# Attention heads regrouped by four stack transfers and the kernel's beginning reordered, in a fused decoder layer

**Profiler page.** How to read it: one execution, slowest core, us unless ns; L and a number is a source line. 1 busy time by engine, 2 the same in 40 slices (tenths; PEclk the granted TensorE clock), 3 DMA queues, 4 the chain that set the end, 5 groups by cost and what they waited for, 6 DMA issues and landing times. The chain is left out here.

```text
span 1298.0 us, 33415 instructions
## 1 busy us (share of the span) xinstructions
PE 1148.5 (88%) x10020; PEld 816.5 (63%) x10082; DVE 1002.2 (77%) x3160; ACT 881.2 (68%) x1821; POOL 953.9 (73%) x1048
## 2 busy tenths in 40 slices
PE   4779999999999999999766799999999999999985
PEld 3566776766767776677534566666666666666652
DVE  4467877777787777787659588898888888888972
ACT  4477877777787777778737266666667666666654
POOL 1157766766776676767743699999999999999972
PEclk9879999999999999999675899999999999999996
DMA  6244655555445555444455434444444444344400
GB/s 197 74 154 122 208 180 175 174 184 157 138 159 177 177 175 185 157 136 144 164 195 181 125 123 130 134 137 137 137 137 128 126 118 127 130 131 135 130 26 25
DMA packets 87840, 186.57 MB, mean 144 GB/s; under 512 B 12176, under 2 KB 28816, under 8 KB 87760
## 3 DMA queue, kind: packets, MB, share of 16 engines
q1 hardware_dynamic: 86896, 185.02, 44.7%
q10 hardware_dynamic: 864, 0.66, 0.2%
HBM read 105.86 MB, written 54.61 MB: 124 GB/s over the span
## 5 line engine op out<-in xcount | busy, mean ns | idle before, releaser
L625 ACT ACTIVATE prob<-masked,negmax 128x128 f32<-128x128 f32 (+1 forms) x512 | 206.4, 454 | 68.1 <-DVE negmax L754 66.5
L754 DVE CUSTOM_DVE_ANT_0 masked<-s_ps,mask_f 128x128 f32<-128x128 f32 (+1 forms) x512 | 161.1, 351 | 34.7 <-issue 27.7
L997 PE MATMUL y_ps<-kv,toep 128*128 128x288 f16 x640 | 184.8, 289 | 1.4 <-DVE prod L1333 1.4
L998 PE MATMUL y_ps<-kv,toep 128*128 128x288 f16 x640 | 184.4, 288 | 0.0
L999 PE MATMUL y_ps<-kv,toep 128*128 128x288 f16 x640 | 184.3, 288 | 0.0
L388 POOL TENSOR_TENSOR kv_f<-c_in 128x1024 f32<-128x1024 f32 x64 | 143.8, 2247 | 38.8 <-DMA c_in<-in_ctxr 38.8
L760 DVE TENSOR_TENSOR pT_lo<-t_ps,pT_hi 128x384 f16<-128x384 f32 x256 | 140.8, 550 | 40.5 <-ACT pT_hi L633 40.3
L1053 PE MATMUL f_ps<-w1T,xiT 128*128 128x512 bf16 (+1 forms) x736 | 168.5, 364 | 2.7 <-ACT xiT L1174 0.9
L1232 POOL TENSOR_TENSOR tree<-prod 128x512 f32<-128x512 f32 x128 | 163.1, 1274 | 1.3 <-DVE prod L1333 1.3
L1181 ACT ACTIVATE silu<-gate,sx 128x512 f32<-128x512 f32 (+1 forms) x96 | 66.0, 688 | 139.8 <-DVE gate L1387 139.8
L395 POOL TENSOR_TENSOR kv_s<-kv_f,kv_s 128x1152 f16<-128x1152 f32 x64 | 152.2, 2379 | 4.2 <-ACT kv_s L639 3.9
(11 more groups left out here) (156 smaller groups left out, 3532.6 us busy)
## 6 DMA issues: line engine op xcount, KB each, us to landing
kv_pairs<-kv_s SPq DMA_DIRECT2D x64, 576.0 KB, 3.9
kv<-kv_pairs SPq DMA_DIRECT2D x32, 1152.0 KB, 8.0
c_in<-in_ctxr SPq DMA_DIRECT2D x64, 192.0 KB, 3.5
x_in<-in_x SPq DMA_DIRECT2D x16, 512.0 KB, 6.5
q_st<-q_hi SPq DMA_DIRECT2D x128, 64.0 KB, 2.0
k_st<-k_hi SPq DMA_DIRECT2D x128, 64.0 KB, 2.0
x_res<-in_x SPq DMA_DIRECT2D x16, 512.0 KB, 6.8
x_after_attention<-x_out SPq DMA_DIRECT2D x16, 512.0 KB, 5.4
```

The lines of the kernel that those rows point to most:

```text
L625: ins = nc.scalar.activation(prob[h % 2][:, at:at + w], masked[h % 2][:, at:at + w], ACT.Exp, bias=negmax[:, h % 2, t:t + 1], scale=-1.0)
L754: ins = nc.vector.tensor_tensor_reduce(masked[h % 2][:, at:at + w], s_ps[h % 2][:, at:at + w], mask_f[:, S - w:S], -1.0, FAR, ALU.add, ALU ...
L997: nc.tensor.matmul(dst, toep[p][:, 0, taps], c[:, 0, m], start=mt == 0, stop=False)
L998: nc.tensor.matmul(dst, toep[p][:, 0, taps], c[:, 1, m], start=False, stop=False)
```

**Timings so far.**

- median of 3 runs: 1299.46 us (1297.61 to 1300.56)
- the profiled execution's own time: 1299.82 us
- its span in the profile: 1298.0 us
- PE (TensorE matmul) busy: 1148.5 us, 88%
- DVE (VectorE) busy: 1002.2 us, 77%
- ACT (ScalarE) busy: 881.2 us, 68%
- POOL (GpSimd) busy: 953.9 us, 73%
- first scores matmul, last scores matmul: 51.7 us, 650.6 us

**Reference program.**

```python
q = (x @ q_w.T + q_b).reshape(b, s, H, HD).transpose(0, 2, 1, 3)   # x is the layer norm of the input
k = (x @ k_w.T + k_b).reshape(b, s, H, HD).transpose(0, 2, 1, 3)
v = (x @ v_w.T + v_b).reshape(b, s, H, HD).transpose(0, 2, 1, 3)
scores = jnp.einsum('bhqd,bhkd->bhqk', q, k) * SCALE               # causal mask, then softmax
out = jnp.einsum('bhqk,bhkd->bhqd', attn, v)
return out.transpose(0, 2, 1, 3).reshape(b, s, H * HD) @ o_w.T + o_b
...
x = x + attention(layernorm(x))
x = x + long_convolution(ctx, ctx, layernorm(x))      # products of pairs of ctx rows, Toeplitz matmuls
x = x + quantised_ffn(layernorm(x))
```

**Change tried.** The head loop goes by stack position: head number h is now position j = h // 4 of tile t = h % 4, so four consecutive heads read one stack. The attention output, its bias and the values matmul index heads accordingly; the value bias is two instructions for one. There are four stack semaphores, one for each j, each counting six transfers, and TensorE waits for one ahead of heads 0, 4, 8 and 12. q and k halves get two buffers each, and ScalarE no longer waits for the stack before writing them. SyncE issues stacks 0 and 1, then a ctx load and a pair store, then stack 2, a ctx load, stack 3, a pair store. At the beginning the query scale goes into the split of its weights (one VectorE pass fewer), VectorE instead of ScalarE normalises batch 0, the key and value weights are split among the first jobs, TensorE waits for query and key weights separately, V of batch 1 becomes part of round 0, and the output weights are split in round 0.

```diff
 JOBS0 = ([("X", m, 0, 0, 0) for m in range(TT)] + [("QK", m, 0, 0, 0) for m in range(DT)]
-         + [("V", m, 0, 0, 0) for m in range(TT)] + [("X", m, 1, 0, 0) for m in range(TT)]
-         + [("V", m, 1, 0, 0) for m in range(TT)])
+         + [("V", m, 0, 0, 0) for m in range(TT)] + [("X", m, 1, 0, 0) for m in range(TT)])
+W_SCALE = (SCALE, 1.0, UP, UP)
...
-    return [j for j in ROUND if not isinstance(i, int) or 0 <= i + j[2] < B and (i, j[0]) != (0, "V")]
+    return [j for j in ROUND if not isinstance(i, int) or 0 <= i + j[2] < B]
...
-    q_hi, q_lo = sb("q_hi", [P, DT, S], F16), sb("q_lo", [P, DT, S], F16)
-    k_hi, k_lo = sb("k_hi", [P, DT, S], F16), sb("k_lo", [P, DT, S], F16)
+    q_hi, q_lo, k_hi, k_lo = ([sb(f"{n}{p}", [P, DT, S], F16) for p in range(2)] for n in ("q_hi", "q_lo", "k_hi", "k_lo"))
...
-    stacked = sem("stacked")
+    stacked = [sem(f"stacked{j}") for j in range(HPT)]
...
+    heads = lambda row, g: row.rearrange("p (t j c) -> p t j c", t=DT, j=HPT)[:, :, g]
...
+    def stack_parts(p, j):
+        rows = slice(HD * j, HD * j + HD)
+        for r, (q, k) in enumerate(((q_hi, k_hi), (q_hi, k_lo), (q_lo, k_hi))):
+            yield q_st[p][HD * r:HD * r + HD, j], q[p][rows]
+            yield k_st[p][HD * r:HD * r + HD, j], k[p][rows]
...
                 alone(sp, started)
-                sp.wait_ge(g_free, before)
-                for dst, src in stack_parts(p):
-                    sp.dma_start(dst, src).then_inc(stacked, 16)
+                reached(sp, stacked[j], i * (6 * 16))
+                for dst, src in stack_parts(p, j):
+                    sp.dma_start(dst, src).then_inc(stacked[j], 16)
...
-                    stack(i + 1, 1 - p, jobs_before(i) + k)
+                    sp.wait_ge(g_free, jobs_before(i) + k)
+                    stack(i + 1, 1 - p, 0)
+                    stack(i + 1, 1 - p, 1)
                 load_ctx(i, 3)
                 store_pairs(i, 0)
+                if has(jobs, "QK"):
+                    stack(i + 1, 1 - p, 2)
                 if not last:
                     load_ctx(i + 1, 0)
+                if has(jobs, "QK"):
+                    stack(i + 1, 1 - p, 3)
                 store_pairs(i, 1)
...
-                a = att[p][:, :, g * P:(g + 1) * P]
-                nc.gpsimd.tensor_tensor(a, a, bv_b[:, None, g * P:(g + 1) * P].broadcast_to([P, TT, P]),
-                                        ALU.add).then_inc(attb_done, 1)
+                for t in range(TT):
+                    a = heads(att[p][:, t, :], g)
+                    ins = nc.gpsimd.tensor_tensor(a, a, heads(bv_b[:], g), ALU.add)
+                ins.then_inc(attb_done, 1)
...
                     for w, side in both:
+                        if off == 0 and m == 0:
+                            pe.wait_ge(w_split, w + 1)
...
-                bank, (t, j) = s_ps[h % 2], divmod(h, HPT)
+                bank, (j, t) = s_ps[h % 2], divmod(h, HPT)
+                if t == 0:
+                    pe.wait_ge(stacked[j], (hn // H + 1) * (6 * 16) if isinstance(hn, int) else (hn - h) * 6 + 6 * 16)
...
-                pe.wait_ge(stacked, (i + 1) * (24 * 16))
+                if isinstance(i, int) and i == 1:
+                    pe.wait_ge(w_split, 4)
...
-                    if m == 0:
-                        reached(act, stacked, (i + off) * (24 * 16))
...
             weights_high(0)
-            normalise(0, 0)
-            weights_high(1)
...
                 high(0, 0, k, j, g_ps[k % G])
+                if k == TT - 1:
+                    weights_high(1)
                 if k == TT:
+                    weights_high(2)
+                if k == TT + 1:
                     normalise(1, TT)
-                    weights_high(2)
-            weights_high(3)
...
+                    if isinstance(i, int) and i == 0 and s == 11:
+                        weights_high(3)
...
             row_stats(0)
-            dve.wait_ge(w_in[0], 16)
-            nc.vector.tensor_scalar(raw[0], raw[0], SCALE, None, ALU.mult).then_inc(wq_scaled, 1)
+            dve.wait_ge(shift_done, 1)
+            for t in range(TT):
+                nc.vector.tensor_scalar(x_n[:, t, :], x_in[:, t, :], rstd[:, t:t + 1], shift[:, t:t + 1], ALU.mult,
+                                        ALU.add).then_inc(xn_done, 1)
             weights_low(0)
-            weights_low(1)
-            dve.wait_ge(small_done, 1)
             for k, j in enumerate(JOBS0):
                 if k == TT:
+                    weights_low(1)
+                    dve.wait_ge(small_done, 1)
+                low(0, 0, k, j, g_ps[k % G], k)
+                if k == TT:
                     row_stats(1)
+                if k == TT + 1:
                     weights_low(2)
-                low(0, 0, k, j, g_ps[k % G], k)
-            weights_low(3)
...
+                    if first and s == 12:
+                        weights_low(3)
```

More of the change, by code:

```diff
@@ L198, in attention @@
     eye_in, small_in = sem("eye_in"), sem("small_in")
-    wq_scaled = sem("wq_scaled")
     w_hi_done = sem("w_hi_done")
@@ L264, in load_weights, with stack @@
                 sp.dma_start(raw[n], w.rearrange("(t p) o -> p t o", p=P)).then_inc(w_in[n], 16)
-            def stack(i, p, before):
+            def stack(i, p, j):
+                if not isinstance(i, int):
+                    sp.lower_val(i * (6 * 16))
                 alone(sp, started)
-                sp.wait_ge(g_free, before)
-                for dst, src in stack_parts(p):
-                    sp.dma_start(dst, src).then_inc(stacked, 16)
+                reached(sp, stacked[j], i * (6 * 16))
+                for dst, src in stack_parts(p, j):
+                    sp.dma_start(dst, src).then_inc(stacked[j], 16)
             def residual(i):
@@ L309, in _ @@
             load_ctx(0, 1)
-            stack(0, 0, 1 + max(n for n, j in enumerate(JOBS0) if j[0] == "QK"))
+            sp.wait_ge(g_free, 1 + max(n for n, j in enumerate(JOBS0) if j[0] == "QK"))
+            for j in range(HPT):
+                stack(0, 0, j)
             def body(i, p):
@@ L324, in body @@
                     k = 1 + max(n for n, j in enumerate(jobs) if j[0] == "QK")
-                    stack(i + 1, 1 - p, jobs_before(i) + k)
+                    if not isinstance(i, int):
+                        sp.lower_val((i + 1) * (6 * 16))
+                    alone(sp, started)
+                    sp.wait_ge(g_free, jobs_before(i) + k)
+                    stack(i + 1, 1 - p, 0)
+                    stack(i + 1, 1 - p, 1)
                 load_ctx(i, 3)
                 store_pairs(i, 0)
+                if has(jobs, "QK"):
+                    stack(i + 1, 1 - p, 2)
                 if not last:
                     load_ctx(i + 1, 0)
+                if has(jobs, "QK"):
+                    stack(i + 1, 1 - p, 3)
                 store_pairs(i, 1)
@@ L526, in values @@
                     reached(pe, att_done, gn)
-                bank = o_ps
+                bank, head = o_ps, h % HPT * HPT + h // HPT
                 for q, tiles in ((0, ((0, 0),)), (1, ((0, 1), (1, 2)))):
@@ L533, in values @@
                         last = kt == q
-                        nc.tensor.matmul(dst, ph, v_hi[p][:, kt, h, 0:VW], start=kt == 0, stop=False)
-                        nc.tensor.matmul(dst, ph, v_lo[p][:, kt, h, 0:VW], start=False, stop=False)
-                        mm = nc.tensor.matmul(dst, pl, v_hi[p][:, kt, h, 0:VW], start=False, stop=last)
+                        nc.tensor.matmul(dst, ph, v_hi[p][:, kt, head, 0:VW], start=kt == 0, stop=False)
+                        nc.tensor.matmul(dst, ph, v_lo[p][:, kt, head, 0:VW], start=False, stop=False)
+                        mm = nc.tensor.matmul(dst, pl, v_hi[p][:, kt, head, 0:VW], start=False, stop=last)
                 mm.then_inc(pv_done, 1)
@@ L540, in _ @@
             for k, j in enumerate(JOBS0):
[L541 to L546, removed]
+                if j[0] == "V" and j[1] == 0:
+                    pe.wait_ge(w_split, 3)
                 job(0, 0, k, k, JOBS0, 0, g_ps[k % G], TT)
-            pe.wait_ge(w_split, 4)
             pe.wait_ge(small_done, 1)
@@ L602, in high @@
                 if name == "QK":
-                    if m == 0:
-                        reached(act, stacked, (i + off) * (24 * 16))
-                    nc.scalar.activation(q_hi[:, m, :], bank[:, 0:S], ACT.Identity, bias=bq_s[:, m:m + 1])
-                    ins = nc.scalar.activation(k_hi[:, m, :], bank[:, S:2 * S], ACT.Identity, bias=bk_s[:, m:m + 1])
+                    nc.scalar.activation(q_hi[q][:, m, :], bank[:, 0:S], ACT.Identity, bias=bq_s[:, m:m + 1])
+                    ins = nc.scalar.activation(k_hi[q][:, m, :], bank[:, S:2 * S], ACT.Identity, bias=bk_s[:, m:m + 1])
                 if name == "V":
@@ L641, in weights_high @@
             def weights_high(n):
[L643 to L647, removed]
+                act.wait_ge(w_in[n], 16)
```

(9 more changed lines are left out.)

**Effect.** New time over old: 0.9653, so faster.

The changed kernel took 1253.53 us (median of 4, 1251.83 to 1255.45) against 1298.53 us of the kernel before on the same chip: ratio 0.9653, 95% interval 0.9636 to 0.9671, so 45 us less.

What follows compares the result with a forecast made beforehand. With the stack and pair store waits gone, TensorE's 35.4 us of work was taken to set each round, at about 36.1 us. Savings of 16 + 3 + 24 = 43 us gave 1256 us, range 1240 to 1273.

Steps and rivals of the forecast that it cites:

- The holds named: Attention rounds: 24 transfers in SyncE's queue gate the next round and delay the pair store, costing ScalarE 3.3 us a round.
- The sum: Whole kernel: 16 us from the beginning, 3 from round 0 and 24 from rounds 1 to 15, 43 us saved.
- The beginning: Ahead of round 0: first scores near 36 instead of 51.7 us, a gain of 16 us.
- Rounds 1 to 15: Attention rounds after the first: both waits go, a round takes about 36.1 us, 1.6 x 15 = 24 us saved.
- The first scores at 36 us: Start of round 0: 5 us from the reordering and 11 from waiting for six transfers, against 51.7 us before.
- The reordering: Beginning: one VectorE pass less, earlier normalisation and split waits bring the end of the first QK jobs about 5 us forward.
- Round 0: First attention round: gains two V jobs (about 5 us of TensorE), loses its wait; 36.8 becomes some 34 us, 3 saved.
- The strongest rival: Rounds: stacks 2 and 3 behind ctx loads stall heads 8 and 12 by 3 us, 1325 us; chance of slower 0.03.
- The second stage: After the attention rounds: keeps its length, since its chain of waits runs through GpSimd's sums.
- The queue as such: SyncE's queue: transfers pass one by one at 0.63 us each, so 18 fewer to wait for saves 11 us.

**Why the prediction was right, and where a term was off.**

The main cause of the 45 us: before the change, 24 transfers passed in one burst through SyncE's in-order queue in the second half of each round of attention, and made two holds. One was the stack itself (TensorE waited for its last transfer), the other the pair store behind the burst, for which ScalarE stood 3.3 us a round. With both gone, rounds 1 to 15 took 531.0 us, against 560.8 us with both put back: 30 of the 45 us. The rest lies ahead of round 1.

Neither half of the change brought this alone. With a wait for each of the four stacks but the burst kept whole, TensorE no longer waited for a stack, and rounds 1 to 15 still took 561.9 us. With loads and store moved in among the transfers but one wait for all 24, the rounds took 586.1 us and the kernel 1319.1 us. The second of these does not show what the pair store is worth without the four waits, as that order also makes the last transfer later.

- *The holds named.* The prediction said that QK jobs, 24 transfers and the next round close a loop, and that the pair store is caught in it. Right; it took both away and did not ask what either was worth alone. Of the two things behind the burst, the store mattered and the ctx load did not: with four waits, the store in the middle of the burst and the ctx loads behind it, GpSimd waited 3.6 us a time and the rounds took 528.9 us.
- *The sum: 43 us forecast, 45 measured.* It is closer than its terms, and that is partly luck. The beginning brought 14.7 us (first maximum) for 16, round 0 cost 1.2 us where 3 were to be gained, and rounds 1 to 15 brought 32.2 us for 24: one term was 8 us short, the two others together 5.5 us too high.
- *Rounds 1 to 15: 24 us forecast, 32.2 measured.* The mechanism was right (after the change TensorE was busy 69.5 of 71.7 us in a pair of rounds), the size off. The prediction set a round at 36.1 us, from TensorE's busy 35.4 of 37.8 us plus gaps; the difference is 1.7 us and not the 1.6 that it multiplied by 15. Measured over rounds 1 to 14, a round went from 38.0 to 35.7 us. In rounds 4 to 12 the gain was 2.0 us each; the two rounds before the last, 37.5 and 38.2 us before, took 34.9 and 33.3 us and brought 7.5 us by themselves, and why these gained more was not isolated. The busy time from which the floor was taken came from one round, and the rounds are not alike: 41.6 and 34.5 us alternate in the kernel before by VectorE's maxima.
- *The first scores at 36 us: 37.2 measured.* The prediction added 5 us from the reordering and 11 from waiting for six transfers instead of 24. The reordering moved the first stack by 3.2 us, and the first maximum by 3.1 us where one wait was kept (49.3 against 52.4). With the reordering in place, four waits instead of one brought 12.2 us more (37.1 against 49.3). But these 12 us can be had only behind the reordering: with the old beginning and split stacks the first scores stood at 51.25 us behind the output weights' split, as far as before the change (51.7).
- *Round 0: 3 us shorter forecast, 1.2 us longer measured.* This step failed. It counted the two V jobs and the stack wait that goes, but put the split of the output weights, which the change moves to heads 11 and 12, at nothing: 1.90 us of ScalarE right behind 1.51 us of normalisation, then 2.41 us of VectorE. TensorE was busy only 2.0 of 4 us from 64 to 68 us, where the granted clock was 0.68, and again from 68 to 72 us, where it was 0.50, which is 1.2 GHz; it stayed at 0.50 to 76 us and was 0.61 from 76 to 80 us, though TensorE was then busy all the time. With that split ahead of round 0 the round took 30.8 instead of 36.9 us, and the first maximum came 1.5 us later. The Trainium skill, "TensorE: Matmul & The Clock Gate", section "What's actually happening", says that an idle array goes back to half of its clock. The trace agrees in the level, 0.50, but TensorE was not idle before it: it was busy for half of the time.
- *The strongest rival* was that stacks 2 and 3 stand behind ctx loads that wait for GpSimd, and that heads 8 and 12 stall. It did not happen. From round 1 to round 14 the queue stood idle no longer than 0.3 us ahead of either load (in round 0 once for 1.0 us), and head 8 begins 16 us or more into its round, when stack 2 has long landed (in round 7 its last transfer was issued at 286.6 us, and head 8 began at 306.4). Loads and store among the transfers have a price of another kind: they stretch the 24 from 15.1 to 17.7 us. Where a round waited for all four stacks at its head, TensorE stood 3.0 us a round for the last one, against 0.6 with the 24 in one piece, and the kernel was 1.4% slower than before.
- *The second stage* kept its length (646.7 and 646.9 us), as forecast.
- *The queue as such.* Transfers of 64 KB left SyncE at 0.63 us each, and each landed 2.0 us after its issue by the page of the profile. The Trainium skill, "DMA: Bandwidth & Descriptors", section "Issuing engines are not separate DMA queues", calls the sequencer's time usually small beside the transfer. For one transfer here it is under a third; for 24 in a row the queue's 15.2 us set the date, and the measurement decides. The Trainium skill, "DMA: Bandwidth & Descriptors", section "Anatomy of one DMA — SWDGE (gpsimd) path", which describes transfers issued by GpSimd, says that a semaphore wait happens on the issuing sequencer ahead of dispatch. The trace shows the same for SyncE: its queue stood for GpSimd ahead of a ctx load ten times between 150 and 500 us, 77.7 us in all, on a load that stands outside the burst.

Still open: what the pair store's earlier place is worth with one wait, if the last transfer is not made later by it; how much of round 0's length the V jobs carry on their own (with neither these jobs nor the split in it, round 0 took 33.1 us); and whether two further edits add up, the ctx loads behind the whole burst (1248.7 us) and the output weights' split ahead of round 0 (1249.4 us). Each one's ratio to the kernel before has an interval that overlaps that of the changed kernel, so neither is shown to be faster than its 1253.5 us.

**What to carry to other kernels.**

When one in-order queue feeds several engines, list for every transfer behind a burst who waits for it, and date both ends: one hold can hide another. Here, taking away only the wait for the whole stack left the rounds as they were (561.9 against 560.8 us), because the pair store's hold remained. Putting other transfers among those of a burst also makes its last one later, and that pays only if nobody waits for the last one. Splitting a wait pays where the consumer really takes the parts one after another and the first part has nothing else ahead of it. A pass of 2 us moved from the beginning "into the work" is not free if it lands on two engines that feed TensorE one after the other: it cost 6 us there and 1.5 us where it had been.

**What the runs showed of the hardware beyond that.**

By VectorE's maxima the rounds of one loop body of two were not alike even when nothing waited for a transfer: 37.1 and 34.6 us in the changed kernel. The rows show unequal work between the cuts, and not a wait: TensorE was busy 36.55 us with 413 matmuls in the one and 32.93 us with 360 in the other. VectorE also stood up to 2.4 us ahead of the first maximum of a pass of the loop for nothing that the profile shows ("issue"), and up to 3.8 us in the kernel before. That is not what makes the rounds differ: with the ctx loads behind the burst the longest such wait from 150 to 500 us was 0.5 us, and the rounds still alternated between 37.0 and 34.6 us. Its cause was not isolated. And a late load that only GpSimd waits for cost nothing at 3.6 us a round: GpSimd was busy 53.8 of 71.6 us in a pair of rounds of that kernel, and its waits for VectorE became shorter by about as much.
